# Three changes of order in a perceiver block on eight cores: maxima by bank, a later centring, and the experts' products and turns

### Which function is being tuned?

```python
x = x + L0_xattn(layernorm(x), ctx)      # 8 heads of 64; 128 rows against 2048 context rows
x = x + L0_attn(layernorm(x))            # gated linear attention
x = x + L0_ffn(layernorm(x))             # attention of chosen rows
x = x + L1_xattn(layernorm(x), ctx)
x = x + L1_attn(layernorm(x))            # "last attention"; ends in out @ w_out + b_out
x = x + L1_ffn(layernorm(x))             # experts

# L0_xattn, the first attention
sim = einsum('bihd,bjhd->bhij', q, k) * SCALE
attn = softmax(sim, axis=-1)             # its row maximum over 2048 keys is what the change touches
# L1_attn
scores = dot * dot / (q_norm_sq + k_norm_sq - 2.0 * dot + EPSILON) + causal_mask
# L1_ffn, E = 16 experts, H = 128
sel    = sigmoid(einsum('bsd,ed->bse', x, expert_sel))
scores = relu(einsum('bsd,edh->bseh', x, keys))
out    = einsum('bseh,ehv,bse->bsv', scores, values, sel)
```

### What does the change do?

Three edits. (1) The row maximum of a head of the first attention is taken by one reduction for each of the four banks, each behind its own bank's scores, and a reduction over the four results, instead of two reductions over two banks each and a minimum of two. (2) GpSimd's centring of the last output weights waits for the addition of epsilon to the squared queries instead of for the queries themselves. (3) In the experts TensorE computes both products with the keys in full, then turns the first and the second hidden part, and then multiplies with the values; the numbers of the events follow that order.

```diff
-        negmax2 = keep("negmax2", [P, XH, 2])
+        negmax4 = keep("negmax4", [P, XH, NCH])
...
-        ESELT_PS, EGATE_PS, ESQ_PS, EH0_PS, EHT0_PS, EH1_PS, EHT1_PS, EY0_PS, EY1_PS, EOUT0_PS, EOUT1_PS = range(1, 12)
+        ESELT_PS, EGATE_PS, ESQ_PS, EH0_PS, EH1_PS, EHT0_PS, EHT1_PS, EY0_PS, EY1_PS, EOUT0_PS, EOUT1_PS = range(1, 12)
...
-            pool.wait_ge(a_dve, AQM_DONE)
+            pool.wait_ge(a_dve, AQM2_EPS_DONE)
             for k in range(KD):
                 pool.wait_ge(out_summed, AWO_SUMMED + k)
                 centre(aw_o[:, k, :], awo_mean[:, k:k + 1]).then_inc(awo_centred, 1)
...
-            def maximum(n, i):
-                dve.wait_ge(s_ps, NCH * n + 2 * (i + 1))
-                ins = dve.tensor_reduce(negmax2[:, n, i:i + 1], PS[:, 2 * i:2 * i + 2, :], AX.XY, ALU.max, negate=True)
-                if i == 1:
-                    link(ins)
-                    dve.tensor_tensor(negmax[:, n:n + 1], negmax2[:, n, 0:1], negmax2[:, n, 1:2], ALU.min
-                                      ).then_inc(max_done, 1)
+            def maximum(n):
+                for j in range(NCH):
+                    dve.wait_ge(s_ps, NCH * n + j + 1)
+                    ins = dve.tensor_reduce(negmax4[:, n, j:j + 1], PS[:, j, :], AX.X, ALU.max, negate=True)
+                link(ins)
+                dve.tensor_reduce(negmax[:, n:n + 1], negmax4[:, n, :], AX.X, ALU.min).then_inc(max_done, 1)
...
-            maximum(0, 0)
-            maximum(0, 1)
+            maximum(0)
             take_late_values(2)
...
                 if n + 1 < XH:
-                    maximum(n + 1, 0)
-                    maximum(n + 1, 1)
+                    maximum(n + 1)
...
             expert_hidden(0, 5, range(KD)).then_inc(e_ps, 1)
-            expert_hidden(1, 2, range(KD - 1))
+            expert_hidden(1, 2, range(KD)).then_inc(e_ps, 1)
             turn_hidden(0, 6)
-            expert_hidden(1, 2, range(KD - 1, KD)).then_inc(e_ps, 1)
+            turn_hidden(1, 1)
             pe.wait_ge(eval_in, 16 * GROUPS)
             pe.wait_ge(x_done, 10)
             pe.wait_ge(e_act, EHT0_DONE)
             expert_values(0, 7, range(2))
-            turn_hidden(1, 1)
             expert_values(1, 4, range(2))
```

### What does the profiler show before the change?

The page is one execution under the profiler, slowest core; times in us unless marked ns, Lnnn a source line. Parts: engine busy times, 40 slices in busy tenths (PEclk is TensorE's granted clock), DMA queues, the critical chain, the costliest instruction groups (busy, mean ns, idle before and its releaser), DMA issues.

```text
span 246.7 us, 4597 instructions; the slowest of 8 cores (244.5 to 246.7 us)
## 1 busy us (share of the span) xinstructions
PE 236.7 (96%) x1833; PEld 193.3 (78%) x1833; DVE 136.4 (55%) x286; ACT 120.7 (49%) x285; POOL 52.7 (21%) x66
## 2 busy tenths in 40 slices
PE   7999999999999999999999999989999998999995
PEld 7878889888888788887887888765789887784852
DVE  0569363927146577677841677453457474358432
ACT  2168355446244666766672544963441532457210
POOL 1000610000000000019100325039909602253000
DMA  5995500000000400089389998264029969999800
GB/s 156 270 320 87 203 0 4 1 0 0 3 0 0 168 2 3 3 271 288 124 217 292 270 294 217 81 142 158 0 42 248 323 177 285 257 257 287 305 7 11
DMA packets 24037, 35.59 MB, mean 144 GB/s; under 512 B 4208, under 2 KB 10432, under 8 KB 24016
## 3 DMA queue, kind: packets, MB, share of 16 engines
q1 hardware_dynamic: 23584, 34.52, 47.9%
q10 hardware_dynamic: 432, 0.79, 1.1%
HBM read 35.24 MB, written 0.07 MB: 143 GB/s over the span
## 4 chain that ended last, share of the span: by engine, by line
PE 78%; DVE 12%; ACT 6%; issue 2%; POOL 0%; ACTq 0%; DVEq 0%; POOLq 0%
PE PS L1436 65%; PE PS L1461 9%; PE PS L2078 3%; DVE negmax L1027 2%; ACT probs L688 1%; ACT c_p L852 1%; DVE negmax L1030 1%; DVE c_pt_lo L991 1%; DVE bn L964 1%; DVE c_max L1279 1%; DVE a_qm L1350 0%; ACT gsig L757 0%; ACT c_pt_hi L631 0%; ACT a_p L913 0%; ACT gsig L763 0%
## 5 line engine op out<-in xcount | busy, mean ns | idle before, releaser
L991 DVE TENSOR_TENSOR kst<-PS,kst 64x512 fp32r<-64x512 f32 x32 | 22.0, 688 | 23.3 <-ACT kst L631 22.7
L631 ACT ACTIVATE kst<-PS 64x512 fp32r<-64x512 f32 x32 | 18.9, 592 | 13.2 <-PE PS L1436 12.7
L688 ACT ACTIVATE probs<-PS,negmax 128x512 f32<-128x512 f32 x32 | 21.6, 686 | 6.2 <-DVE negmax L1030 6.2
L1027 DVE TENSOR_REDUCE negmax<-PS 128x1 f32<-128x1024 f32 x16 | 19.2, 1219 | 2.0 <-PE PS L1436 2.0
L573 POOL CAST gwv_hi<-gwv 128x512 fp32r<-128x512 f32 x4 | 2.4, 606 | 78.8 <-DMA gwv<-in_L_attn_Wv 78.8
L1436 PE MATMUL PS<-wkv_hi,ct_hi 128*128 128x512 f32 x48 | 19.1, 398 | 0.0
L1436 PE MATMUL PS<-wkv_lo,ct_hi 128*128 128x512 f32 x48 | 18.7, 390 | 0.0
L1436 PE MATMUL PS<-wkv_hi,ct_lo 128*128 128x512 f32 x48 | 18.7, 390 | 0.0
L1436 PE MATMUL PS<-ct_hi,wkv_hi 128*128 128x512 f32 x48 | 18.1, 396 | 0.3 <-DVE wkv_lo L991 0.3
L1436 PE MATMUL PS<-ct_lo,wkv_hi 128*128 128x512 f32 x48 | 18.0, 394 | 0.0
L1436 PE MATMUL PS<-ct_hi,wkv_lo 128*128 128x512 f32 x48 | 17.8, 390 | 0.0
(11 more groups left out here) (377 smaller groups left out, 517.1 us busy)
## 6 DMA issues: line engine op xcount, KB each, us to landing
e_val<-in_L_ffn_values SPq DMA_DIRECT2D x4, 1024.0 KB, 12.5
cx<-in_ctx SPq DMA_DIRECT2D x2, 1536.0 KB, 11.6
ctx_in<-in_ctx SPq DMA_DIRECT2D x3, 768.0 KB, 6.2
wq_x<-in_L_xattn_Wq SPq DMA_DIRECT2D x1, 1024.0 KB, 14.8
wo_x<-in_L_xattn_Wo SPq DMA_DIRECT2D x1, 1024.0 KB, 5.6
gwv<-in_L_attn_Wv SPq DMA_DIRECT2D x1, 1024.0 KB, 6.2
gwg<-in_L_attn_Wg SPq DMA_DIRECT2D x1, 1024.0 KB, 12.1
gwo<-in_L_attn_Wo SPq DMA_DIRECT2D x1, 1024.0 KB, 14.6
```

What stands on the lines that cost most here:

```text
L631: return act.activation(out_ap, in_ap, ACT.Copy, scale=scale)
L688: act.activation(probs[:, j, :], PS[:, j, :], ACT.Exp, bias=negmax[:, n:n + 1], accum_out=sums[:, n, j:j + 1]).then_inc(exp_done, 1)
L991: return dve.tensor_tensor(out_ap, full, high.bitcast(F32), ALU.subtract)
L1027: ins = dve.tensor_reduce(negmax2[:, n, i:i + 1], PS[:, 2 * i:2 * i + 2, :], AX.XY, ALU.max, negate=True)
```

### How long did it take before?

| | |
|---|---|
| median of 3 runs | 248.71 us (247.93 to 248.86) |
| the profiled execution | 248.4 us, span 246.7 us on its slowest core |
| cores' spans | 244.5 to 246.7 us |
| granted clock of TensorE | 0.999 to 1.0 on all cores |
| TensorE busy | 236.7 us, 96% |
| VectorE busy | 136.4 us, 55% |
| ScalarE busy | 120.7 us, 49% |
| GpSimd busy | 52.7 us, 21% |
| chain that ended last | TensorE 78%, VectorE 12%, ScalarE 6% |

### What did the forecast say?

TensorE, busy for 96% of the span, was taken to bound the kernel. Gains of 0.6 + 0.1 + 0.2 = 0.9 us at most, 0.7 with some loss to later heads, gave 248.0 us, range 247.1 to 249.1.

### Did it help?

Slower: a run takes 2.3% more time than it did.

The changed kernel took 254.04 us, the median of 4 runs (252.05 to 256.09), against 248.79 us before. The ratio is 1.0226, 95% interval 1.0152 to 1.0299: the kernel is slower, whether by 2% is unclear. The two executions without them, 252.05 and 252.24 us, are what the change itself costs: some 3.4 us, or 1.4%, over the 248.71 us of the kernel before (the ratio above has 255.83 in it).

A forecast was written before the change was run, and what follows sets the result against it.

The forecast's parts named there:

- the last attention's term of the sum: Last attention: quicker epsilon addition gives TensorE 0.4 us, but later centring may slow VectorE's score work; 0.1 us gain counted.
- strongest way to the other side: Later centring delays masking and inverse product 1.0 us and more, reductions cost 0.3 us in several heads: 250.0 us; slower 0.07.
- The first attention: First attention: maxima bank by bank come about 0.54 us earlier, cutting TensorE's 0.8 us of waits; 0.6 us gain.
- The experts: Experts: two or three of five switches between products and turns go, second turn waits 0.42 us; 0.2 us gain.

### Why was the prediction wrong?

It forecast 248.0 us, a small gain; the kernel took 254.04, and 252.05 and 252.24 us in the two executions without held cores.

- **The main cause, which it left out, is TensorE's clock.** In the kernel after, TensorE stands idle for 1.24 us ahead of the turns (transposes) of the last attention's probabilities. On 15 of 26 cores its clock then falls; in the profiled execution the fall to 0.50 came 1.1 to 2.3 us behind the end of the idle and lasted 10.2 or 13.7 us. Those cores took 249.8 us (median span), the ones whose clock stayed up 245.5. The time is that of the slowest of eight, so it was lost in every execution. With the idle filled by multiplications that nobody reads, and everything else as changed, the kernel took 247.78 us beside 247.89 of the kernel before, and no core's clock fell. With the centring in its old place and VectorE held up 0.9 us by two copies instead, it took 253.44, and the clock fell on 18 of 32 cores.
- **Where the idle comes from.** Two parts add up. The centring starts behind epsilon's addition, 1.4 us later, and its fourth subtraction (1.20 us) lies on VectorE's masking, whose second instruction takes 1.26 us instead of 0.42: 0.84 us. The maxima by bank bring a pause of 0.44 us on VectorE in the last attention: 0.4 us. The kernel before had an idle of 0.04 us there, the centring alone gave 0.84, the maxima alone 0.40, all three edits 1.24. (With the centring alone it was the product with the inverse that GpSimd held up, 1.15 us instead of 0.42.) With the maxima and the experts changed and the centring put back, the kernel took 247.94 us beside 248.28, a ratio of 0.9977 (0.9967 to 0.9987).
- **The step that failed** is the last attention's term of the sum, "I count 0.1 us of gain". It prices a delay of VectorE as time on the chain alone and puts TensorE's clock at nothing. The prediction saw that the later centring might collide with VectorE, and its strongest way to the other side held 1.0 us and more of delay there, with 0.3 us of waits in several heads, at 250.0 us. The delay came, at 0.84 us, and where the clock stayed up it cost little: with the centring alone such executions took 248.36 to 248.85 us, the kernel before 248.28, with the gain on epsilon's addition in them. What turned it into 3.4 us is what the wait does to the engine that waits. In TensorE's program nothing stands between the own rows' products, which were ready early, and these turns, so every delay there becomes idle; that was not weighed. The profile of the kernel before, with a clock of 0.999 to 1.0 on all cores, held no price for a fall.
- **That the collision would happen could be computed.** By the trace before, epsilon's addition at 0.69 us would end at 219.81, and four centrings behind it, at an estimated 1.30 us each (0.21, 1.04 and the gaps), at some 225.0; the masking and the products with the inverse ran from 224.13 to 226.14, and 0.4 us earlier than that with the gain. They had to meet. The prediction left that at "may be paid for" and set 0.3 us of loss against 0.4 us of gain.
- **The first attention** was mechanically right and a little undersized: the bank-wise maxima were counted at 0.6 us, and both waits of TensorE went, 0.44 and 0.45 us by its busy time from 81 to 100 us and from 100 to 126 on the slowest core of the kernel before. Of these only the first stood on every core; the second, behind the minimum of two that met a GpSimd subtraction, stood on two of eight. The reduction over four numbers ran beside GpSimd's subtraction in 0.16 us (the minimum had taken 1.25 on that slowest core), and the 0.3 us more on VectorE for each head were held by the slack. Not foreseen was the pause that the same edit brings behind it, with its idle of 0.40 us.
- **The experts**, with both products ahead of both turns, gave 0.08 us (8.41 to 8.33), not the 0.2 counted: the second turn waits 0.39 us for VectorE.

The Trainium skill, "TensorE: Matmul & The Clock Gate", section "What's actually happening", says that half rate is the clock's default state and that activity releases it, with 1.2 and 2.4 GHz as the two levels. The traces agree in the levels, 1.00 and 0.50, and in that filling the idle with useless multiplications kept the clock up on 80 of 80 cores. But activity released it late here: core 4 was busy for 12.00 of 12.00 us from 228 to 240 at 0.50 throughout.

What stays open: how far the fall depends on the length of the idle alone. Cores at half were 0 of 76 at 0.40 us (the maxima alone), 0 of 76 at 0.41, 6 of 78 at 0.84, 2 of 80 at 0.96, 15 of 26 at 1.24 and 18 of 32 at 1.32; the two middle ones, in kernels without the maxima by bank, are not in order, and no kernel without that edit had an idle of 1.2 us, so that edit may have a share beside the idle. Why five of eight cores with the same idle of 1.24 us lose their clock and three keep it is open as well. What makes the pause of 0.44 us is not known either; it comes with 16 more instructions in VectorE's program, and its row names only a result of VectorE's own that was done by then.

### What carries over to other kernels?

Before moving an engine's side work "out of the way", lay its new times beside the two-input instructions of the other engine: 0.5 us saved at one collision bought 0.84 us at the next. Price a delay on the chain by what the waiting TensorE does meanwhile; where it has nothing to do, a delay of under a microsecond can cost several (3.4 and 5.5 us here) through the clock of the slowest of eight cores. When cores of one execution differ, read the granted clock by stretch before the chain of waits, and try a few multiplications that nobody reads in the gap: they took 2.05 us of TensorE's time here, and the kernel ran in 247.78 us instead of 252.05 and 252.24.

### What did the runs show of the hardware?

- TensorE's granted clock fell from 1.00 to 0.50 behind an idle of 1.24 us that followed 10 us of unbroken work (10.04 of 10.04 us busy up to 225.04, core 4). It stayed there for 10.2 us on three cores and 13.7 us on two although TensorE was busy (12.00 of 12.00 us on core 4). Three cores with the same instructions and the same idle, in the same execution, kept theirs.
- VectorE and GpSimd hold each other up: the masking's second instruction took 1.26 us instead of 0.42 beside a subtraction of the centring of 1.20, and epsilon's addition 1.20 instead of 0.69 beside one of 1.04. An addition with one input in PSUM (0.76 us for two instructions, as before) beside the centring was not slowed. The Trainium skill, "SBUF — State Buffer", section "Who interferes with whom", says the same: a VectorE instruction with two SBUF inputs and a GpSimd instruction that reads SBUF exclude each other, and a reduction never contends. The trace agrees in both: the reduction over four numbers took 0.16 us at 110.00 and at 115.96, inside GpSimd subtractions that ran from 109.46 and from 115.21 for 1.28 us.
- An edit in VectorE's program (16 more instructions) brought a pause of 0.44 us at a place about 100 us later. It stood there on all eight cores in four of the five profiled kernels with the maxima by bank, in the fifth on the six cores that were not held at 0.94, and on none in the three without.
